# Reordering the input gates, the ReLU shares and the last stores of a two-layer conditioned residual kernel, with every transfer one block in memory

**Profiler page.** One profiled execution on the slowest core, in us unless ns is written; L12 is line 12 of the kernel. 1 busy time (PEld: TensorE's weight loads), 2 busy tenths in 40 slices (PEclk: granted clock), 3 DMA queues, 4 the chain that ended last, 5 costly groups with the idle time before them and its releaser, 6 DMA issues.

```text
span 56.0 us, 1017 instructions
## 1 busy us (share of the span) xinstructions
PE 50.3 (90%) x336; PEld 28.7 (51%) x336; DVE 44.0 (79%) x79; ACT 34.6 (62%) x73; POOL 39.4 (70%) x30
## 2 busy tenths in 40 slices
PE   4999559999999999999999999999999999899500
PEld 2338359888873835616623233236643743599400
DVE  0020798999899879999998997999997886999800
ACT  0190713949841969769989975999977994140000
POOL 1000092775999999999999999999999999600000
PEclk9999999999999999999999999999999999999999
DMA  0568999600000000000000000000000310000592
GB/s 0 146 117 293 328 387 375 233 10 0 0 0 0 6 0 12 0 0 0 0 0 0 6 0 0 0 12 0 0 0 0 124 63 0 0 0 0 186 313 63
DMA packets 3684, 3.74 MB, mean 67 GB/s; under 512 B 352, under 2 KB 2912, under 8 KB 3680
## 3 DMA queue, kind: packets, MB, share of 16 engines
q1 hardware_dynamic: 3104, 3.23, 17.5%
q10 hardware_dynamic: 576, 0.46, 2.7%
HBM read 2.64 MB, written 1.05 MB: 66 GB/s over the span
## 4 chain that ended last, share of the span: by engine, by line
POOL 43%; PE 19%; DVE 12%; DMA 8%; POOLq 6%; issue 4%; SPq 1%; DVEq 0%
POOL pairs L281 36%; PE z_ps L691 13%; DMA x_sb<-xT_in 8%; POOLq L58 6%; POOL low L273 5%; DVE pair_sum L528 4%; PE lin_ps L731 3%; DVE y L576 2%; PE z_ps L756 2%; POOL uT L261 2%; DVE y L584 2%; DVE sum_ps L455 1%; POOL x2T L268 1%; DVE x L569 1%; PE z_ps L686 1%
## 5 line engine op out<-in xcount | busy, mean ns | idle before, releaser
L281 POOL TENSOR_TENSOR pairs<-aT 128x1024 f32<-128x1024 f32 x16 | 30.1, 1910 | 1.0 <-ACT aT L345 1.0
L357 ACT ACTIVATE h<-z_ps 128x512 f32<-128x512 f32 x41 | 21.7, 611 | 4.7 <-PE z_ps L763 2.5
L528 DVE TENSOR_REDUCE pair_sum<-pairs 128x32 f32<-128x1024 f32 x16 | 18.9, 1211 | 0.9 <-POOL pairs L281 0.9
L778 PE MATMUL sum_ps<-h,gather_sb 128*32 128x512 f32 x96 | 12.4, 602 | 0.0
L255 POOL TENSOR_TENSOR xq<-x_sb,qe 128x256 f32<-128x256 f32 (+1 forms) x5 | 3.9, 791 | 7.9 <-ACT qe L327 7.9
L691 PE MATMUL z_ps<-zT,wl_sb 128*128 128x256 f32 x24 | 5.7, 382 | 1.2 <-DVE zT L482 1.2
L759 PEld LDWEIGHTS z_ps<-high,pick_r 32*128 32x128 f32 x44 | 2.4, 181 | 7.8 <-ACT h L357 5.7
L678 PE MATMUL z_ps<-const-bfloat16-1.0 128*128 128x512 bf16 (+1 forms) x20 | 5.3, 440 | 0.8 <-PEq L927 0.8
L759 PE MATMUL z_ps<-high,pick_r 32*128 32x512 f32 x44 | 5.9, 495 | 0.0
L731 PE MATMUL lin_ps<-wl_sb,uT 128*128 128x256 f32 x24 | 5.9, 388 | 0.0
L691 PEld LDWEIGHTS z_ps<-zT,wl_sb 128*128 128x128 f32 x24 | 4.4, 190 | 2.0 <-issue 1.5
(11 more groups left out here) (57 smaller groups left out, 56.0 us busy)
## 6 DMA issues: line engine op xcount, KB each, us to landing
outT<-y SPq DMA_DIRECT2D x3, 256.0 KB, 2.3
wl_sb<-w_lin_in SPq DMA_DIRECT2D x2, 256.0 KB, 5.5
x_sb<-xT_in SPq DMA_DIRECT2D x2, 256.0 KB, 5.9
x_sb<-xT_in ACTq DMA_DIRECT2D x2, 128.0 KB, 5.3
x_sb<-xT_in SPq DMA_DIRECT2D x2, 128.0 KB, 5.1
pick_sb<-pick_in SPq DMA_DIRECT2D x1, 256.0 KB, 5.8
outT<-y SPq DMA_DIRECT2D x2, 128.0 KB, 2.4
wl_sb<-w_lin_in SPq DMA_DIRECT2D x1, 128.0 KB, 4.8
```

The costliest lines, as they stand in the source:

```text
L281: nc.gpsimd.tensor_tensor(pairs[:, n % SLOTS, :, :], rows.unsqueeze(2).to_broadcast([P, N, N]), rows.unsqueeze(1).to_broadcast([P, N, N]), ...
L357: nc.scalar.activation(h[:, k % RING * STRIPS + s, :], z_at(k, s)[:, :], ACT.Relu).then_inc(s_h_act, 1)
L528: nc.vector.tensor_reduce(pair_sum[:, n * N:(n + 1) * N], pairs[:, n % SLOTS, :, :], mybir.AxisListType.X, ALU.add, apply_absolute_value=T ...
L778: mm = nc.tensor.matmul(sum_ps[s * N:(s + 1) * N, :], gather_sb[:, c, :], h[:, k % RING * STRIPS + s, :], start=(c == 0), stop=(c == CHUNK ...
```

**Timings so far.**

| what | value |
|---|---|
| time before, median of 3 runs | 57.32 us (57.30 to 57.53) |
| profiled execution: its own time, its span | 58.04 us, 56.0 us |
| busy share of the span: PE, DVE, ACT, POOL | 90%, 79%, 62%, 70% |
| chain that ended last: POOL, PE, DVE, DMA | 43%, 19%, 12%, 8% |
| of this chain, pair tiles on POOL (L281) | 36% |
| ReLU tiles on ScalarE: count, mean | 41, 611 ns |
| DMA | 3.74 MB in 3684 packets |
| TensorE's granted clock | 1.0 in the mean |

**Task.**

```python
def _L0_cond_ref(v, q, W3, b3, W2, b2):
    q_emb = relu(q @ W3 + b3)
    v_sum = jnp.sum(v, axis=1, keepdims=True)
    x = (n * v + v_sum) * q_emb[:, None, :]
    return relu(x @ W2 + b2)

def _L1_cond_ref(v, q, W1, b1, W2, b2, W3, b3):
    qe = relu(q @ W3 + b3)
    pairs = (v[:, :, None, :] + v[:, None, :, :]) * qe[:, None, None, :]
    h = relu(jnp.einsum('nijd,de->nije', pairs, W1) + b1)
    x = jnp.sum(h, axis=2)
    return relu(x @ W2 + b2)

x = x + _L0_cond_ref(x, cond_1024, ...)
x = x + _L1_cond_ref(x, cond_1024, ...)
```

**Change tried.** ScalarE computes the first layer's gates before it shifts inputs, shifts group 1 before group 0, and takes the shifts of the later layer at other places of its list. VectorE forms the first product's half input before it sums the second half. Ten instead of seven ReLU strips go to VectorE, and others than before. GpSimd's, VectorE's and TensorE's lists are reordered in some places; the last group's second part comes before the own group's second half. The own results leave from ScalarE's queue. Every transfer of inputs, queries, weights and results now reads or writes one contiguous block of device memory; the host lays them out so.

```diff
--- before.py
+++ after.py
@@ -40,7 +40,7 @@
 Q_COLS = Q0 + D
 
 
-ON_VECTOR = [(), (), (1,), (), (3,), (3,), (1, 2), (0,), (), (), (1,), ()]
+ON_VECTOR = [(), (), (1, 2), (0, 3), (), (0, 2), (3,), (), (1,), (), (0, 2), ()]
 
 
 def on_scalar(k, s):
@@ -53,7 +53,7 @@
                if kk < k or ss <= s)
 
 
-def build(nc, xT, q_pack, b1, w_lin, ident_m, pick_m, gather_m, outT):
+def build(nc, x_halves, x_groups, q_parts, b1, w_halves, w_all, ident_m, pick_m, gather_m, outT):
     ctx = ExitStack()
     with ctx:
         def sb(name, shape, dt=F32):
@@ -219,16 +219,16 @@
         @block.sync
         def _(sp):
             def weight(n):
-                sp.dma_start(wl_sb[:, n, :, :], w_lin[n].rearrange("(k p) e -> p k e", p=P)).then_inc(s_wl[n], 16)
+                sp.dma_start(wl_sb[:, n, :, :], w_all[n - 1].rearrange("p (k e) -> p k e", k=KD)).then_inc(s_wl[n], 16)
 
             def inputs(g):
-                sp.dma_start(x_sb[:, g, :], xT[:, g, :]).then_inc(s_x[g], 16)
-
-            sp.dma_start(q_sb[:, 0:Q_HALF], q_pack[:, 0:Q_HALF]).then_inc(s_q[0], 16)
-            sp.dma_start(half(x_sb, 0, 0), half(xT, 0, 0)).then_inc(s_x[0], 16)
-            sp.dma_start(wl_sb[:, 0, 0, :], w_lin[0, 0:P, :]).then_inc(s_wl[0], 16)
-            sp.dma_start(half(x_sb, 1, 0), half(xT, 1, 0)).then_inc(s_x[1], 16)
-            sp.dma_start(q_sb[:, Q0:], q_pack[:, Q0:]).then_inc(s_q[2], 16)
+                sp.dma_start(x_sb[:, g, :], x_groups[g - 2]).then_inc(s_x[g], 16)
+
+            sp.dma_start(q_sb[:, 0:Q_HALF], q_parts[0]).then_inc(s_q[0], 16)
+            sp.dma_start(half(x_sb, 0, 0), x_halves[0, 0]).then_inc(s_x[0], 16)
+            sp.dma_start(wl_sb[:, 0, 0, :], w_halves[0]).then_inc(s_wl[0], 16)
+            sp.dma_start(half(x_sb, 1, 0), x_halves[1, 0]).then_inc(s_x[1], 16)
+            sp.dma_start(q_sb[:, Q0:], q_parts[2]).then_inc(s_q[2], 16)
             weight(1)
             inputs(2)
             inputs(3)
@@ -237,13 +237,12 @@
             sp.dma_start(gather_sb[:, :, :], gather_m).then_inc(s_gather, 16)
             sp.dma_start(id_sb[:, :], ident_m).then_inc(s_id, 16)
             weight(2)
-            for g in (1, 2, OWN):
+            for g in (1, 2):
                 sp.wait_ge(s_y[g], KD)
-                sp.dma_start(outT[:, g, :], y[:, g, :]).then_inc(s_out, 16)
+                sp.dma_start(outT[g], y[:, g, :]).then_inc(s_out, 16)
             for t in range(PER):
                 sp.wait_ge(s_y[LAST], KD * (t + 1))
-                sp.dma_start(outT[:, LAST, :].rearrange("p (k r) -> p k r", k=KD)[:, :, t * P:(t + 1) * P],
-                             rows_of(y, LAST, t)).then_inc(s_out, 16)
+                sp.dma_start(outT[LAST, :, t * D:(t + 1) * D], y[:, LAST, t * D:(t + 1) * D]).then_inc(s_out, 16)
             sp.wait_ge(s_out, 16 * (LAST + PER))
 
         @block.gpsimd
@@ -298,9 +297,9 @@
             pair(5)
             low_part(2)
             pair(6)
-            low_part(3)
             pair(7)
             pair(8)
+            low_part(3)
             pair(9)
             pair(10)
             pair(11)
@@ -312,10 +311,10 @@
 
         @block.scalar
         def _(act):
-            act.dma_start(q_sb[:, Q_HALF:Q0], q_pack[:, Q_HALF:Q0]).then_inc(s_q[1], 16)
-            act.dma_start(half(x_sb, 0, 1), half(xT, 0, 1)).then_inc(s_xb_in[0], 16)
-            act.dma_start(wl_sb[:, 0, 1, :], w_lin[0, P:, :]).then_inc(s_wl0b, 16)
-            act.dma_start(half(x_sb, 1, 1), half(xT, 1, 1)).then_inc(s_xb_in[1], 16)
+            act.dma_start(q_sb[:, Q_HALF:Q0], q_parts[1]).then_inc(s_q[1], 16)
+            act.dma_start(half(x_sb, 0, 1), x_halves[0, 1]).then_inc(s_xb_in[0], 16)
+            act.dma_start(wl_sb[:, 0, 1, :], w_halves[1]).then_inc(s_wl0b, 16)
+            act.dma_start(half(x_sb, 1, 1), x_halves[1, 1]).then_inc(s_xb_in[1], 16)
 
             def gates(layer):
 
@@ -364,6 +363,10 @@
                 act.wait_ge(s_turn, LAST + t)
                 nc.scalar.copy(rows_of(x2T, LAST, t), by_half(turn_end[t][:, 0:D])).then_inc(s_x2T[LAST], 1)
 
+            def own_out():
+                act.wait_ge(s_y[OWN], KD)
+                act.dma_start(outT[OWN], y[:, OWN, :]).then_inc(s_out, 16)
+
             def first():
 
                 nc.scalar.activation(first_act[:, :], nc.const_aps.tensor(1.0, (P, 1), F32), ACT.Relu)
@@ -373,75 +376,73 @@
                 nc.scalar.copy(pick_r[:, :, :], pick_sb[:, :, :]).then_inc(s_pick_r, 1)
 
             first()
+            gates(0)
+            shifted(1, 0)
+            shifted(1, 1)
             shifted(0, 0)
-            gates(0)
             shifted(0, 1)
             gates(1)
-            shifted(1, 0)
-            shifted1(0, 0)
-            shifted(1, 1)
+            own_rows(0)
+            shifted(2, 0)
+            own_rows(1)
+            high_part(1)
+            shifted(2, 1)
+            pick_parts()
             shifted(3, 0)
-            shifted(2, 0)
-            own_rows(0)
-            shifted1(1, 0)
-            pick_parts()
-            shifted(2, 1)
-            own_rows(1)
             shifted(3, 1)
-            high_part(1)
             cut(0, 0)
             cut(0, 1)
             cut(0, 2)
             cut(0, 3)
+            shifted1(1, 0)
             cut(1, 0)
             cut(1, 1)
             cut(1, 2)
-            shifted1(3, 0)
+            shifted1(0, 0)
+            shifted1(2, 0)
+            shifted1(1, 1)
             cut(1, 3)
-            shifted1(2, 0)
             cut(2, 0)
-            cut(2, 2)
             cut(2, 3)
             high_part(2)
-            cut(3, 0)
             shifted1(2, 1)
             cut(3, 1)
             cut(3, 2)
-            cut(3, 3)
-            high_part(3)
             cut(4, 0)
             cut(4, 1)
             cut(4, 2)
-            cut(5, 0)
+            cut(4, 3)
             cut(5, 1)
-            cut(5, 2)
+            cut(5, 3)
+            high_part(3)
             cut(6, 0)
-            cut(6, 3)
+            cut(6, 1)
+            cut(6, 2)
+            shifted1(3, 0)
+            turned(1)
+            cut(7, 0)
             cut(7, 1)
             cut(7, 2)
             cut(7, 3)
             cut(8, 0)
-            cut(8, 1)
-            turned(1)
             cut(8, 2)
             cut(8, 3)
             cut(9, 0)
             cut(9, 1)
             cut(9, 2)
-            shifted1(0, 1)
-            shifted1(1, 1)
             cut(9, 3)
-            cut(10, 0)
-            cut(10, 2)
+            shifted1(3, 1)
+            cut(10, 1)
             cut(10, 3)
             cut(11, 0)
             cut(11, 1)
             cut(11, 2)
             cut(11, 3)
+            shifted1(0, 1)
             turned(2)
-            shifted1(3, 1)
             turned_end(0)
             turned_end(1)
+            own_out()
 
         @block.vector
         def _(dve):
@@ -581,7 +582,7 @@
                 dve.wait_ge(s_x1b[LAST], KD)
                 for k in range(KD):
                     dve.wait_ge(s_lin2[LAST], t * KD + k + 1)
-                    nc.vector.scalar_tensor_tensor(out=rows_of(y, LAST, t)[:, k, :], in0=lin_end[t][k][:, 0:P],
+                    nc.vector.scalar_tensor_tensor(out=y[:, LAST, t * D + k * P:t * D + (k + 1) * P], in0=lin_end[t][k][:, 0:P],
                                                    scalar=neg_b2[:, KD + k:KD + k + 1],
                                                    in1=rows_of(x1b, LAST, t)[:, k, :],
                                                    op0=ALU.max, op1=ALU.add).then_inc(s_y[LAST], 1)
@@ -597,14 +598,14 @@
 
             columns()
             summed_half(0, 0)
+            first_mixed()
+            first_gated()
             summed_half(0, 1)
-            first_mixed()
             gated_sum(0, 1)
-            first_gated()
             summed_half(1, 0)
+            mixed(0, 1)
             summed_half(1, 1)
             gated_sum(1, 0)
-            mixed(0, 1)
             gated_sum(1, 1)
             mixed(1, 0)
             mixed(1, 1)
@@ -621,41 +622,44 @@
             gated_sum(2)
             mixed(2)
             summed(3)
+            gated_sum(3)
             rows(1)
-            gated_sum(3)
+            mixed(3)
             own_total()
-            mixed(3)
             layer0(2, 0)
             own_linear()
             layer0(2, 1)
             gated1(2, 0)
             gated1(2, 1)
+            add_up(0)
             layer0(3, 0)
             layer0(3, 1)
-            add_up(0)
             add_up(1)
             add_up(2)
+            rows(2)
             cut(2, 1)
-            rows(2)
             add_up(3)
+            cut(2, 2)
+            cut(3, 0)
+            cut(3, 3)
             add_up(4)
+            add_up(5)
+            with_self(1)
             rows(3)
-            add_up(5)
-            cut(4, 3)
-            with_self(1)
+            cut(5, 0)
+            cut(5, 2)
             add_up(6)
-            cut(5, 3)
-            cut(6, 1)
-            cut(6, 2)
-            cut(7, 0)
```

(64 more changed lines are left out.)

**After the run.** Faster: a run takes 1.5% less time than it did.

The changed kernel takes 56.69 us (median of 4 runs, 56.61 to 56.71) against 57.38 us before (median of 4 runs): 0.69 us less, ratio 0.985 with a 95% interval of 0.981 to 0.989. The gain is small but clear of the noise. The time lies inside the predicted range, 0.3 us above the forecast.

What follows compares the result with a forecast made beforehand. The prediction took GpSimd's pair tiles to bound the middle; from 57.3 us it took 0.4 us (head order), 0.2 us (earlier input landing) and 0.3 us (tail), giving 56.4 us, range 55.4 to 57.3 us.

Steps and rivals of the forecast that it cites:

- GpSimd's pair tiles pass the head's gain on to the tail: Middle: GpSimd bounds, pair tiles holding 36% of the waits; own rows sooner moves nearly everything behind, if TensorE and VectorE keep up.
- The feared price of three more ReLU tiles: Middle, rival: 2.07 us more on VectorE frees banks late, TensorE stalls, time near 58.5 us; slower given 0.10.
- The gates need no input and come soon after 6 us: Head: the gates, at 6.39 us before, need no input and can be done soon after 6 us; within the 0.4 us term.
- The order of the head: Head: the second half's sum, 0.38 us, leaves the path to zT and the gates come sooner; 0.4 us counted.
- The inputs land sooner, by up to 0.5 us, of which 0.2 us was counted: Head: input landing at 5.91 us may come sooner with whole blocks in memory, up to about 0.5 us; 0.2 us counted.
- The tail gives 0.3 us by order and queue, and the stores' landing stays the same: Tail: own results last, on another queue, let the final store start at the write, 0.3 us; landing about the same.

**Why the prediction was right in direction and range, and what its sum had wrong.**

The main cause of the 0.69 us is the memory layout. The first half of the input is there at 3.71 to 4.17 us in the six traces with the new layout and at 5.12 to 5.91 us in the three with the old one. With the layout alone, all lists and queues as before, the kernel took 56.63 us against 57.63 us, ratio 0.982 (0.976 to 0.989), which is the whole change's ratio (0.985, 0.981 to 0.989) within the intervals. With all the new orders and the old layout it took 57.18 us, ratio 0.992 (0.989 to 0.995). So the orders add nothing that the times show once the layout is there. The two gains don't add; by the traces both shorten the wait ahead of zT, the first product's input (7.05 us before, 6.60 us with the layout alone, 6.05 us with the orders alone), but the input's landing also differs between executions, by up to 0.79 us at the old layout, and no run holds it still.

- **GpSimd's pair tiles pass the head's gain on to the tail: right.** From the first pair tile to the last pair sum it is 35.3 us before, after, and with the ReLU shares put back. The feared price of three more ReLU tiles on VectorE never came: its busy time rose from 44.0 to 45.8 us, and that interval did not move. GpSimd's list has no pause in it in any trace. But the chain that ended last ran 43% through GpSimd and 19% through TensorE before, and runs 16% and 62% through them after; with the ReLU shares put back it is 44% and 36%. So in the change GpSimd is no longer shown to be the only bound, and that TensorE, 92% busy, keeps up is as much a condition as before.
- **The gates need no input and come soon after 6 us: right in time**, at 5.90 us in the profile after; but what sets it, the warm-up matmuls ahead of the gates' products on TensorE, was not named. The order of the head was put at 0.4 us, for taking the sum of the second half of the input off the path; at equal gate times zT starts 0.31 us sooner with it than without it (6.29 against 6.60 us). With the new layout both halves are summed long before the gates, and the 0.31 us come from a small product that the old order puts ahead of zT and that waits for both gates.
- **The inputs land sooner, by up to 0.5 us, of which 0.2 us was counted: the landing was mis-sized.** It came 2.0 us sooner (5.91 to 3.92 us), and little of it was usable, because the gates stood behind 4.64 us of warm-up matmuls on TensorE. With the gates' products moved behind the sixth of these zT started at 4.86 instead of 6.38 us; then the rest of the warm-up and the first product's weights, at 6.21 us, and the next group's inputs, at 6.85 us, bound it. That kernel took 56.22 us against 56.68 us. But the change with the old ReLU shares and middle lists took 56.27 us, and the change with the old order of the last results 56.41 us, both with the gates behind the whole warm-up, which ended sooner in their traces. So the gain in time is not shown to come from the gates. A step that a transfer had hidden became the bound: look for what would end last once the named wait is gone.
- **The tail gives 0.3 us by order and queue, and the stores' landing stays the same: this is the step that failed.** The tail, from the last pair sum to the end, did fall by 0.45 us (7.41 to 6.96 us), but the layout gave 0.39 to 0.42 us of it and the order 0.03 to 0.06 us. The final store does start at the last write, as said; but with the own results last, that write ends 4.50 us after the last pair sum starts instead of 4.36 us, so the final store starts only 0.16 us sooner (4.53 instead of 4.69 us). Its issue is also shorter and ends 0.32 us sooner (4.88 instead of 5.20 us), but with the new layout the kernel then ends 2.08 us after the issue, where the old order took 1.88 us. The final store is now 256 KB instead of 128 KB and comes from another queue; which of the two costs these 0.2 us was not separated. The Trainium skill, in "DMA: Bandwidth & Descriptors", section "Issuing engines are not separate DMA queues", says that issuing from several engines saves only the time of issuing; no run here changed the queue alone.
- **The size.** The forecast was 0.92 us, of which 0.6 us lay at the head and 0.3 us at the tail. The profiled executions show 0.71 and 0.45 us, but those of before (58.04 and 58.27 us) were longer than its median of 57.38 us. Taking the tail's 0.45 us from the measured 0.69 us leaves about 0.2 us for the head in those runs; by the middle span of seven later runs (55.8 against 54.9 us) it is about 0.4 us. So the head was counted too large and the tail too small and for the wrong cause, and that the sum came within 0.3 us of the time is in part luck.

What stays open: why the warm-up took 4.64, 4.37 or 3.91 us in different executions; the last section shows that TensorE reached its full pace at different times, but not why. How much of the 0.3 to 0.4 us by which the change ran longer than its variants with the old order of the last results or the old middle lists this explains was not tested by itself; by the traces, whose pair tiles start 0.4 us apart and which agree from there on, nearly all. Which strided transfer, the first inputs or those queued with them, held the others back was not separated either. Nor was the step between rows separated from their length: the change also made the rows of the later weights longer (2 KB instead of 1 KB) and those of the last group's results (1 KB instead of 512 bytes), which is where the DMA packets fall from 3684 to 3172.

**What to carry to other kernels.**

Lay out each transfer of inputs and results as one block in device memory where the host can do it for nothing: here that alone was worth as much as the whole change. Price an earlier landing by the next thing that ends last, here the gates behind TensorE's warm-up, and not by the landing itself. For a last store, ask when the write before it ends in the new order and how long the kernel runs on after the issue, not only what stood ahead of it. Compare variants from a mark behind the noisy head, such as the first pair tile, not by the time alone.

**What the hardware showed that was not expected.**

- A store of 256 KB in rows of 2 KB landed in 2.5 us when the rows stood 8 KB apart in device memory and in 2.0 us as one block; the last group's stores, in flight beside it, had shorter rows then too. From 3 to 4 us, among the loads, the DMA moved 94 to 136 GB/s in the three traces with the old layout and 263 to 340 GB/s in the six with the new one. The Trainium skill, "DMA: Bandwidth & Descriptors", section "Latency and other measured facts", lists copies whose rate falls as the step between rows grows from 512 KiB (207 GB/s) to 4 MiB (103 GB/s), and advises padding the step or laying tiles out contiguously. The traces here show slower transfers at a step of 8 KB already; whether for the same reason, no run shows.
- The same warm-up of fifteen matmuls ended 0.7 us apart between executions, and TensorE's pace changed at different times. In the change its wide matmuls stood 0.43 us apart up to 4.57 us:

```profile
3.72 0.15 PEld L682 LDWEIGHTS z_ps<-const-bfloat16-1.0 128*128 128x128 bf16 x1 [0.28 <-issue]
4.14 0.15 PEld L682 LDWEIGHTS z_ps<-const-bfloat16-1.0 128*128 128x128 bf16 x1 [0.28 <-issue]
4.57 0.57 PEld L682 LDWEIGHTS z_ps<-const-bfloat16-1.0 128*128 128x128 bf16 x5 [0.28 <-issue]
```

The Trainium skill, "TensorE: Matmul & The Clock Gate", section "Wait — 56ns, not 53.3ns?", gives 426.7 ns from start to start for 512 columns at 1.2 GHz and 215.7 ns at 2.4 GHz, so the spacing here is that of the lower level. The view prints a granted clock of 1.00 for this stretch all the same, but that is no measurement: the trace's own records of the granted clock begin only at 5.64 us, with the full 2.4 GHz, and the view prints 1.00 where there is none. In a second execution of the same kernel they begin at 6.58 us. The same two gate products, which start just past 5.7 us, took 0.39 us in the first and 0.63 us in the second:

```profile
5.70 0.39 PE L690 MATMUL z_ps<-q_sb 128*128 128x128 f32 x2
```

```profile
5.73 0.63 PE L690 MATMUL z_ps<-q_sb 128*128 128x128 f32 x2
```

In the traces with shorter warm-ups the records begin sooner: at 4.70 us where it took 4.37 us, and at 3.74 us where it took 3.91 us. TensorE had run the warm-up without a pause in all of them, so these traces do not show why the clock rose at different times, only that the warm-up's length follows it.
